# Second attention of a four-stage layer: all weight folds in the join ahead of it, units as a pipeline

**Profiler page.** How to read it: one execution, slowest core, us unless ns; L and a number is a source line. 1 busy time by engine, 2 the same in 40 slices (tenths; PEclk the granted TensorE clock), 3 DMA queues, 4 the chain that set the end, 5 groups by cost and what they waited for, 6 DMA issues and landing times.

```text
span 530.0 us, 11007 instructions
## 1 busy us (share of the span) xinstructions
PE 388.9 (73%) x3690; PEld 266.7 (50%) x3691; DVE 370.7 (70%) x910; ACT 226.7 (43%) x473; POOL 129.5 (24%) x135
## 2 busy tenths in 40 slices
PE   2567776752466767611999999999999999828892
PEld 1345654552234444301665655756657488716671
DVE  5999999867697788648658568586595737772451
ACT  1777888641178789711112131331303232224340
POOL 1073000000545564310000000094000069242332
PEclk9977788855598799965899999999999999958997
DMA  8954560121112122153130412402000270432000
GB/s 275 418 231 173 185 243 36 53 107 42 30 41 61 50 62 57 40 178 117 55 125 16 141 58 81 139 0 79 0 0 1 81 258 2 158 95 76 21 32 20
DMA packets 18133, 50.82 MB, mean 96 GB/s; under 512 B 2248, under 2 KB 6480, under 8 KB 17072
## 3 DMA queue, kind: packets, MB, share of 16 engines
q1 hardware_dynamic: 15152, 42.46, 22.5%
q0 software_dynamic: 2944, 7.88, 5.3%
HBM read 43.51 MB, written 6.82 MB: 95 GB/s over the span
## 4 chain that ended last, share of the span: by engine, by line
PE 55%; DVE 26%; issue 9%; ACT 5%; DMA 2%; POOL 1%; another core or an unknown queue 0%; DVEq 0%; ACTq 0%; SPq 0%; POOLq 0%
PE bank L875 13%; PE bank L1093 7%; PE bank L983 5%; PE bank L884 5%; DVE mx L1382 4%; PE bank L895 2%; DVE raw L1421 2%; PE bank L792 2%; PE bank L919 2%; PE bank L781 2%; PE bank L942 2%; ACT hidT L1201 2%; PE bank L774 2%; PE bank L929 2%; PE bank L731 1%
## 5 line engine op out<-in xcount | busy, mean ns | idle before, releaser
L569 POOL TENSOR_TENSOR WE<-WE,wT 128x512 f32<-128x512 f32 x32 | 40.4, 1304 | 181.8 <-DMA WE<-_L_ffn_expert_masks_dram 181.8
L1592 DVE TENSOR_TENSOR roped<-bank,cst 128x512 f32<-128x512 f32 x96 | 61.8, 685 | 31.2 <-PE bank L875 29.9
L549 POOL DMA_INDIRECT xg<-x_rows,owner_b x24 | 23.4, 976 | 112.6 <-DVE owner_b L394 91.0
L875 PE MATMUL bank<-XNT_hi,AW_hi 128*128 128x512 f32 x96 | 41.7, 434 | 0.6 <-issue 0.2
L1246 ACT ACTIVATE prob<-prob 128x512 f32<-128x512 f32 x16 | 10.0, 630 | 69.4 <-DVE prob L1601 69.4
L875 PE MATMUL bank<-XNT_lo,AW_hi 128*128 128x512 f32 x96 | 37.9, 395 | 0.0
L875 PE MATMUL bank<-XNT_hi,AW_lo 128*128 128x512 f32 x96 | 37.9, 394 | 0.0
L884 PE MATMUL bank<-roped,MW 128*64 128x512 f32 x128 | 31.0, 605 | 0.0
L983 PE MATMUL bank<-VW,ctxT 128*128 128x256 f32 x128 | 30.8, 386 | 0.0
L781 PE MATMUL bank<-W,hidT 128*128 x96 | 16.3, 286 | 18.5 <-ACT hidT L1201 17.5
L766 PE MATMUL bank<-W,xgT 128*128 x96 | 28.5, 425 | 1.3 <-ACT xgT L1188 0.7
(11 more groups left out here) (293 smaller groups left out, 942.5 us busy)
## 6 DMA issues: line engine op xcount, KB each, us to landing
raw<-in_L_ffn_w_dram SPq DMA_DIRECT2D x8, 1536.0 KB, 7.5
f_all<-in_L_xattn_fold_dram SPq DMA_DIRECT2D x8, 768.0 KB, 4.4
kv<-in_keys_values_dram SPq DMA_DIRECT2D x8, 656.0 KB, 8.3
WE<-_L_ffn_expert_masks_dram SPq DMA_DIRECT2D x5, 768.0 KB, 7.0
WE<-_L_ffn_expert_masks_dram SPq DMA_DIRECT2D x3, 1024.0 KB, 9.3
f_rot<-in_L_xattn_rot_dram SPq DMA_DIRECT2D x8, 256.0 KB, 5.1
yg<-y_rows SPq DMA_DIRECT2D x8, 256.0 KB, 4.8
x_tok<-pay SPq DMA_DIRECT2D x8, 256.0 KB, 2.2
```

What stands on the lines that cost most here:

```text
L549: pool.indirect_dma_start(out=xg[j % 4][:].bitcast(U32), out_offset=None, in_=x_rows, in_offset=bass.IndirectOffsetOnAxis(ap=RB.owner[:, j ...
L569: pool.tensor_tensor(WE[:, e], WE[:, e], wT[:], ALU.mult).then_inc(WE_ready, 1)
L875: mm = pe.matmul(bank[g][:], a[:, k, c * P:(c + 1) * P], b[:, k, g * 512:(g + 1) * 512], start=k == 0 and i == 0, stop=k == 1 and i == 2)
L1592: ins = dve.tensor_tensor(roped[n][:, r, :].rearrange("p (b s) -> p b s", s=S), src, cst[:, None, at:at + S].to_broadcast([P, 8, S]), ALU. ...
```

**Old kernel.**

| | us | share of the span |
|---|---|---|
| three runs | 533.5, 533.9, 537.6 | |
| profiled execution, span | 530.0 | |
| TensorE matmul busy | 388.9 | 73% |
| TensorE weight load busy (overlaps the matmuls) | 266.7 | 50% |
| VectorE busy | 370.7 | 70% |
| ScalarE busy | 226.7 | 43% |
| GpSimd busy | 129.5 | 24% |

**Computes.**

```python
x = x + L0_xattn(layernorm(x), ctx_512, ctx_512)
x = x + L0_ffn(layernorm(x), ...)
x = x + L1_xattn(layernorm(x), ctx_512, Wq, w_kc_q, w_kc_kv, W_qr, W_kr, Wo)
x = x + L1_ffn(layernorm(x), ...)

def L1_xattn(hidden_q, kv_c, Wq, w_kc_q, w_kc_kv, W_qr, W_kr, Wo):   # 16 heads
    q_big = einsum('bshk,hkq->bshq', hidden_q @ Wq.T, w_kc_q)        # 192 per head
    q_big = rope(q_big)                                              # by position
    kv_r  = rope(kv_c)
    q_r = einsum('bshq,hqr->bhsr', q_big, W_qr)
    k_r = einsum('bld,hdr->bhlr', kv_r, W_kr)
    attn = softmax(einsum('bhsr,bhlr->bhsl', q_r, k_r))
    ctx_c = einsum('bhsl,bld->bhsd', attn, kv_r)
    ctx_lat = einsum('bhsd,hkd->bhsk', ctx_c, w_kc_kv)
    return concat_heads(ctx_lat) @ Wo.T
```

**Patch.** All eight folds are made one after the other: unit 0's where it was, the other seven right behind the mixture's last block. Their inputs (one joined transfer a unit instead of two) are loaded into seven places, five of them during the mixture's blocks; the eighth reuses the first place and is loaded behind the returned rows. The products stay in slots that the expert masks take over later, four masks for each unit that is done. For units 2 to 7 ScalarE copies the products out of the banks, and VectorE makes the lower part of `AW` from the copy during the units. In the units the projections 0 and 1 of the next unit stand ahead of the scores, and the softmax steps of VectorE and ScalarE are reordered; loops over units are written out.

```diff
-A_BANKS, V_BANK = (4, 5), 2
-M_BANKS, M_BANKS_0 = (3, 1), (3, 2)
+FOLD_BANKS = ((7, 0, 1, 3),) + 3 * ((4, 5, 6, 7), (0, 1, 2, 3)) + ((4, 5, 6, 7),)
+FOLD_SLOT = (7, 6, 0, 1, 2, 3, 4, 5)
+MASKS_EACH = 4
...
@@ sync
-            for par in range(2):
-                load_fold(par)
+            load_fold(0)
+            load_fold(5)
...
+            for n, u in enumerate((1, 2, 3, 4, 6)):
+                sp.wait_ge(xgT_ready, 7 + 3 * n)
+                load_fold(u)
             for par in range(2):
                 sp.wait_ge(y_stored[par], 16 * (NBLK // 2))
             for c in range(NT // 2):
                 for k in range(2):
                     sp.dma_start(yg[...], y_by_tile[...]).then_inc(rows_in[c], 16)
+            sp.wait_ge(M_ready, 1)
+            load_fold(NU - 1)
...
-            for u in range(2, NU):
-                sp.wait_ge(M_ready, u - 1)
-                load_fold(u)
-                if u - 2 < len(MASKS_EARLY):
-                    load_masks(0, *MASKS_EARLY[u - 2])
...
+            for u in range(NU):
+                sp.wait_ge(keyed, 2 * u + 4)
+                lo = MASKS_EACH * FOLD_SLOT[u]
+                sp.dma_start(WE[:, lo:lo + MASKS_EACH], masks_t[...]).then_inc(f_loaded[u], 16)
...
@@ tensor
             pe.wait_ge(y_copied, NBLK + 1)
-            fold_keys(0, 0, M_BANKS_0)
+            fold_keys(0)
+            for u in range(1, NU):
+                fold_queries(u)
+                fold_values(u)
+                fold_keys(u)
...
-            pe.wait_ge(V_done, 1)
-            pe.wait_ge(M_done, 1)
+            pe.wait_ge(A_copied, 2 * (NU - 2))
+            pe.wait_ge(V_done, NU)
+            pe.wait_ge(M_copied, 2 * (NU - 2))
...
-            rotated(0, 0)
-            fold(1, 0, 1)
-            fold_keys(1, 1)
-            scores(0)
-            with pe.Fori(0, NU // 2 - 1) as i:
-                for u, q, par in ((2 * i + 1, i + 1, 1), (2 * i + 2, i + 1, 0)):
-                    rotated(u, par)
-                    fold(u + 1, q, 1 - par)
-                    turn_probs(u - 1)
-                    fold_keys(u + 1, 1 - par)
-                    scores(u)
-                    contexts(u - 1)
...
+            project(0, 0)
+            project(0, 1)
+            for u in range(NU):
+                project(u, 2)
+                project(u, 3)
+                project(u, 4)
+                to_keys_outer(u, 0)
+                project(u, 5)
+                to_keys_outer(u, 1)
+                to_keys_middle(u)
+                if u + 1 < NU:
+                    project(u + 1, 0)
+                    project(u + 1, 1)
+                else:
+                    project_out(0, 0, NU - 2)
+                if u:
+                    turn_probs(u - 1)
+                scores(u)
+                if u:
+                    contexts(u - 1)
...
@@ scalar
+            def fold(u):
+                banks = [bank[i] for i in FOLD_BANKS[u]]
+                for c in range(2):
+                    act.wait_ge(A_ready, 2 * u + c + 1)
+                    act.activation(AW_hi[u][:, c, :], banks[c][:, 0:2 * QD], ACT.Copy).then_inc(A_done, 1)
+                if u >= 2:
+                    for c in range(2):
+                        act.activation(AW_full[u][:, c, :], banks[c][:, 0:2 * QD], ACT.Copy).then_inc(A_copied, 1)
+                act.wait_ge(M_ready, u + 1)
+                act.activation(VW[:, u, :], banks[2][:, 0:H], ACT.Copy).then_inc(V_done, 1)
+                if u >= 2:
+                    for r, keys in enumerate((banks[3][:, 0:2 * P], banks[2][:, 2 * P:4 * P])):
+                        act.activation(MW[u][:, r, :], keys, ACT.Copy).then_inc(M_copied, 1)
...
+            for u in range(NU):
+                if u == NU - 2:
+                    for par in range(2):
+                        act.wait_ge(y_stored[par], 16 * (NBLK // 2))
+                fold(u)
             act.wait_ge(scales_q_ready, 1)
             for t in range(NT // 2, NT):
                 act.activation(XN[:, t, :], X[:, t, :], ACT.Identity, ...).then_inc(XN_acted, 1)
...
@@ vector
+            def split_rest(u):
+                dve.wait_ge(A_copied, 2 * (u - 2) + 2)
+                dve.tensor_tensor(AW_lo[u][:], AW_full[u][:], AW_hi[u][:].bitcast(F32), ALU.subtract).then_inc(A_less, 1)
...
+            fold(0)
+            fold(1)
...
+            for u in range(NU):
+                for n in (2, 3, 4):
                     rope(u, n)
+                if u:
+                    by_sum(u - 1, 0)
                 rope(u, 5)
+                if u:
+                    by_sum(u - 1, 1)
+                else:
+                    ternary()
+                if u + 1 < NU:
+                    rope(u + 1, 0)
+                    rope(u + 1, 1)
+                if u + 2 < NU:
+                    split_rest(u + 2)
                 for h in range(2):
+                    less_max(u, h)
```

More of the change, by code:

```diff
@@ L201, in build @@
         y = [sb(f"y{i}", [P, H]) for i in range(2)]
-        yg = sb("yg", [P, NT, 2, H])
+        yg = over("yg", "W", [P, NT, 2, H], F32)
+        y_end = place[0]
         assert place[0] <= SBUF_END - 2 * 4 * NT * H
@@ L208, in build @@
         place[0] = b_place
[L209 to L215, removed]
+        place[0] += 2 * 4 * (F_W + R_W)
         VW = sb("VW", [P, NU, H])
@@ L225, in build, with fold_part @@
         WE_k = WE[:].rearrange("p e (k o) -> p e k o", k=2)
[L226 to L232, removed]
+        c_last = place[0]
+        AW_hi, AW_lo, AW_full, MW = [], [], [], []
+        for u in range(NU):
+            place[0] = places["WE"] + MASKS_EACH * FOLD_SLOT[u] * 4 * 2 * H
+            end = place[0] + MASKS_EACH * 4 * 2 * H
+            AW_hi.append(sb(f"AW_hi{u}", [P, 2, 2 * QD], F32R))
+            AW_lo.append(sb(f"AW_lo{u}", [P, 2, 2 * QD], F32R))
+            AW_full.append(over(f"AW_full{u}", f"AW_lo{u}", [P, 2, 2 * QD], F32))
+            MW.append(sb(f"MW{u}", [P, 2, 2 * P]))
+            assert place[0] <= end
+        assert places["AW_hi1"] >= y_end
+        folds = []
+        for i, at in enumerate((b_place, places["xq32"], c_last + 4 * (F_W + R_W), c_last + 8 * (F_W + R_W), c_last,
+                                b_place + 4 * (F_W + R_W), kvr_place)):
+            place[0] = at
+            folds.append(sb(f"fold{i}", [P, F_W + R_W]))
+        assert places["fold3"] + 4 * (F_W + R_W) <= SBUF_END and places["fold1"] + 4 * (F_W + R_W) <= places["xg0"]
+        assert places["fold6"] + 4 * (F_W + R_W) <= places["kvr2"]
+        folds.append(folds[0])
+        f_rot = [f[:, F_W:F_W + R_W] for f in folds]
+        def fold_part(u, lo, n):
+            return folds[u][:, lo:lo + 2 * n].rearrange("p (h n) -> p h n", h=2)
+        f_wq, f_kcq, f_wo, f_kv = ([fold_part(u, lo, n) for u in range(NU)] for lo, n in ((0, H), (2 * H, QD), (2 * H + 2 * QD, H), (4 * H + 2 * QD, S)))
+        place[0] = b_place
+        roped = [sb(f"roped{i}", [P, 2, 512]) for i in range(4)]
+        assert place[0] <= places["VW"]
+        place[0] = kvr_place
+        roped += [sb(f"roped{i}", [P, 2, 512]) for i in range(4, NUNIT)]
+        assert place[0] <= places["kvr2"]
         place[0] = c_last
@@ L298, in build @@
         ctx_loaded, cst_loaded, out_stored = sem("ctx_loaded"), sem("cst_loaded"), sem("out_stored")
-        x_loaded = [sem(f"x_loaded{i}") for i in range(NT // 2)]
+        rows_in = [sem(f"rows_in{i}") for i in range(NT // 2)]
         kv_loaded = [sem(f"kv_loaded{t}") for t in range(4)]
@@ L326, in build @@
         slot_parts_ready, slot_summed, slot_ready = (sem(n) for n in ("slot_parts_ready", "slot_summed", "slot_ready"))
-        y_back, x2_ready, XNT_split = [sem(f"y_back{c}") for c in range(NT // 2)], sem("x2_ready"), sem("XNT_split")
+        x2_ready, XNT_split = sem("x2_ready"), sem("XNT_split")
         scales_q_ready, XN_acted = sem("scales_q_ready"), sem("XN_acted")
         kv_rotated, kv_turned, kvrT_ready = sem("kv_rotated"), sem("kv_turned"), sem("kvrT_ready")
-        f_loaded = [sem(f"f_loaded{i}") for i in range(2)]
-        A_split = sem("A_split")
+        f_loaded = [sem(f"f_loaded{u}") for u in range(NU)]
+        A_split, A_copied, A_less, M_copied = sem("A_split"), sem("A_copied"), sem("A_less"), sem("M_copied")
         A_ready, A_done = (sem(n) for n in ("A_ready", "A_done"))
-        V_ready, V_done, M_ready, M_done = (sem(n) for n in ("V_ready", "V_done", "M_ready", "M_done"))
+        V_done, M_ready, M_done = (sem(n) for n in ("V_done", "M_ready", "M_done"))
         q_ready, roped_ready, keyed, qrT_ready = (sem(n) for n in ("q_ready", "roped_ready", "keyed", "qrT_ready"))
@@ L472, in load_fold @@
             def load_fold(u):
[L474 to L475 removed]
+                sp.dma_start(folds[u][:], fold_in[u]).then_inc(f_loaded[u], 16)
             sp.wait_ge(raw_used, NE)
[L478 to L479 removed]
+            load_fold(0)
+            load_fold(5)
             sp.wait_ge(xrow_ready, 1)
```

(228 more changed lines are left out.)

54 lines of the change are left out of this document (21 added, 33 removed).

**Predicted.** The prediction took TensorE's nearly gapless matmul chain to set the pace in the units, and ScalarE's bank copies the price in the join. 533.9 - 20.2 + 2 = 515.7 us; predicted 516 us, range 509 to 525.

**Effect.** The edit saved 3.6% of the run time.

The changed kernel took 515.1 us (median of four runs, 514.6 to 518.3) against 533.7 us before; the ratio is 0.9644, with a 95% interval from 0.9591 to 0.9696. It is faster by 3.6%.

The account below looks back on a forecast made before the run.

Parts of the forecast that it names:

- Seven folds of 2.9 us leave the path: In the attention's units: TensorE's matmul chain sets the pace, so moving seven folds out saves 7 x 2.9 = 20.2 us.
- VectorE can follow the shorter unit: In the units: VectorE's rotations, softmax and subtraction take about 15 us against some 19 us of matmuls, with softmax beside projections.
- The join loses 2 us net: In the join: the seven moved folds cost 2 us net, added to the forecast time.
- ScalarE empties the banks in 3.2 us a unit: In the join: ScalarE's copies decide the price, 2.9 us a unit matched by TensorE, 3.2 us with handovers.
- starts the normalization 2 us late: End of the join: ScalarE finishes near 250 to 251 and starts its four XN copies about 2 us later than 248.98.
- the warmer clock gives half a microsecond back: In the join: transposes at a warmer clock give back about half a microsecond.
- The expert masks come later but ahead of their use: Masks and GpSimd: they come later but still ahead of their use; no time booked.
- The prediction's strongest rival: Join at clock 0.50, 17 us lost; softmax waits 1 us in eight units: 538.7 us; slower by over 1%: 0.04.
- ScalarE's price: In the join, per unit: two AW_hi copies 0.86 us, two AW_full 0.86, one VW 0.40, two MW 0.80; 2.9 us.

**Why the prediction held for the time, and where it was off.**

**The main cause.** The kernel is faster because the fold products left the attention's units, where every microsecond of TensorE is on the path, for the join, where TensorE and ScalarE had stood idle for about 20 us while VectorE added returned rows; seven units take 129.65 us in place of 150.39. The new order of the units is needed with it, so that the lost matmuls are not replaced by waits for the softmax. Both parts were tried alone, as ratios to the kernel before:

| | old order in the units | new order |
|---|---|---|
| folds' matmul time in the units | 1 (533.7 us) | 0.9968 (0.9936 to 1.0), 533.1 us |
| folds only in the join | 0.9805 (0.9714 to 0.9896), 526.2 us | 0.9644 (0.9591 to 0.9696), 515.1 us |

The ratios are to runs of the kernel before that stand beside each, so they, and not the medians, are to be compared; against the median of all eleven runs beside the two experiments (534.2 us) the 526.2 us would be 0.985. The order alone gives next to nothing, taking the folds out alone 1.5 to 2%, both together 3.6%. (In the run with the matmuls put back they stand on resident data in front of the key products, and the join still has its folds.)

**What the prediction said, step by step.**

- *Seven folds of 2.9 us leave the path, 20.2 us.* With the new order this held. Between the last key matmuls of unit 0 and of unit 7 the traces differ by 20.7 us (150.39 to 129.65). With matmuls of the folds' number and shapes put back, 2.69 us a unit, all of it came back on the chain, and the time rose to 533.1 us.
- *VectorE can follow the shorter unit, because the new order puts the softmax beside projections.* Right, and more depended on it than the prediction's sum shows, which books the whole 20.2 us to the folds. VectorE is busy 14.2 us of a unit's 18.5. With the old order put back and the folds left in the join, it is no busier (363.5 us over the whole execution against 363.1), but its last rotation and sums take 4.4 us behind the last projection against 3.8 us of matmuls; the transposes of the probabilities then wait 0.75 us, the pace is 19.55 us a unit, and the kernel takes 526.2 us.
- *The join loses 2 us net: ScalarE empties the banks in 3.2 us a unit and starts the normalization 2 us late, the warmer clock gives half a microsecond back.* The term is too large, and its own parts add up to 1.5 us, 2 less the half. Measured were 0.5 us net (27.15 to 27.67 us), and in two other traces with the same join, those with the old order and with the matmuls put back, 0.1 and 0.3 us less than before. A fold took 2.9 us and not 3.2, with no handover showing between them. TensorE, busy 10.00 of 10 us, set their pace, and not ScalarE, busy 9.00; two copies of MW took 0.65 us where 0.80 was booked. The 0.5 us go with a first fold of 4.48 us, most of it at the lower clock: in the two other traces the clock was 1.00 there. Counted from the join's start, ScalarE's normalization copies began 1.35 us later than before, and the way from there to the first projection became 0.83 us shorter (4.76 to 3.93).
- *Nothing was booked for the stretch ahead of the join.* The join began 3.1 us later than before (229.72 against 226.59), 2.6 us of it within the mixture's blocks, into which the change put five 1 MB loads. That the loads caused it is not shown: with them moved behind the mixture that stretch took 92.8 us, against 91.0 before and 93.6 to 95.7 in three traces with them, and over all five the lengths go with the granted clock (a mean of 0.89 with the 91.0 us, 0.82 with the 95.7). It offset the smaller join, so that the forecast of 516 us came closer than its parts: that closeness is luck, while the units' 20 us were found where they were looked for. And up to 1.9 us of the 3.1 can belong to the two executions: the medians of the runs differ by 18.6 us, the two traces by 16.7.
- *The expert masks come later but ahead of their use.* So it was: the last were multiplied by 413 us, and the first matmul that reads them started at 459 us; before, it was 450 and 476.

**The way to the other side.** The prediction's strongest rival, 538.7 us, asked for folds at the granted clock of 0.50 through the whole join and for 1 us of softmax waiting in each unit, brought by the new order. Before the change the clock stood at 0.53 and 0.50 where TensorE had no matmul (none from 230 to 250 us). With the folds back to back it was 0.66 from 230 to 235 us and 1.00, that is 2.4 GHz, from then on; in the two other traces with such a join it was 1.00 from 230 us on. The Trainium skill, TensorE: Matmul & The Clock Gate, section "What's actually happening", says of this clock that "the default state is throttled, and activity releases the throttle"; the trace agrees in the main, with 0.50 in the idle join and 1.00 in the filled one, after 0.50 from 232 to 234 us, where matmuls were already running. The microsecond a unit did turn up, but with the old order put back (19.55 against 18.53 us a unit): the danger was real, and the new order met it where the rival had the new order bring it.

**ScalarE's price.** The prediction took the copies out of the banks from rows of the same shape, and most held: 0.49 us for one AW_hi copy, 0.87 us for two of AW_full, 0.38 us for VW. The Trainium skill, ScalarE: Activation LUTs, section "What ACT_TABLE_LOAD costs", gives 186 ns and 0.833 ns an element of a row for an ACTIVATE with immediate scale and bias; that makes an estimate of 0.51 us for 384 elements, and the trace's 0.49 us is close to it.

**What to carry to other kernels.**

Work that depends on weights alone can be moved to any stretch where its engines stand idle; it is worth what it cost on the chain where it was, less what it adds in the new place. Before booking that gain, ask which latency the moved work had been covering: here about half of it was lost with the old order (9.6 of 20.7 us, 5.8 of them with waits for VectorE's softmax sums), and the new order filled the place with projections of the next unit. And such a move needs its inputs early: with five of the loads left to the join, behind the returned rows, the attention began 13 us later.

**What the runs showed of the hardware beyond that.**

A stretch filled with matmuls from its start paid for the lower clock once at most: in the kernel after the first fold took 4.48 us and the six behind it 2.9 us each, and in two other traces with the same join the clock was 1.00 from 230 us on. A load of 1 MB issued behind the returned rows landed after 8.0 us when it stood alone there and after 8.1 us as the first of six; the slowest of the six took 18.8 us. And the mixture's blocks, whose work did not change but for the loads, took between 91.0 and 95.7 us in five traces, with the granted clock dipping at different blocks in each: differences of that size in such a stretch can't be read from a pair of traces.
